# A separate order of work for the first six halves, and one more layer norm whose deviations come from ScalarE's root

**Trace summary.** How to read it: one execution, slowest core, us unless ns; L and a number is a source line. 1 busy time by engine, 2 the same in 40 slices (tenths; PEclk the granted TensorE clock), 3 DMA queues, 4 the chain that set the end, 5 groups by cost and what they waited for, 6 DMA issues and landing times. The chain is left out here.

```text
span 2356.8 us, 28748 instructions
## 1 busy us (share of the span) xinstructions
PE 2186.7 (93%) x8302; PEld 1196.5 (51%) x8302; DVE 2010.2 (85%) x4051; ACT 1684.4 (71%) x2574; POOL 1315.8 (56%) x1213
## 2 busy tenths in 40 slices
PE   6898999989999999999998999989999999988993
PEld 3444565546565555555554555444555545543441
DVE  4777899979999999999998888768788787789995
ACT  3778888878887888888887887845445445447664
POOL 4776788888831444444443333237627637647776
PEclk7999999999999999999999999989999999999997
DMA  4223546535544444444443343233223323254321
GB/s 127 99 95 133 173 143 197 181 121 199 178 134 165 155 144 156 148 159 154 161 161 137 141 150 138 97 118 100 84 84 106 88 85 113 83 165 123 98 79 53
DMA packets 220718, 307.94 MB, mean 131 GB/s; under 512 B 29476, under 2 KB 157210, under 8 KB 220306
## 3 DMA queue, kind: packets, MB, share of 16 engines
q1 hardware_dynamic: 187842, 255.66, 31.9%
q0 software_dynamic: 31360, 50.38, 7.8%
q10 hardware_dynamic: 1360, 0.07, 0.0%
HBM read 126.92 MB, written 180.36 MB: 130 GB/s over the span
## 5 line engine op out<-in xcount | busy, mean ns | idle before, releaser
L825 PE MATMUL pU<-hT,whT 128*128 128x512 f32 x1608 | 759.4, 606 | 42.9 <-ACT zS L1242 27.5
L825 PEld LDWEIGHTS pU<-hT,whT 128*128 128x128 f32 x1608 | 289.9, 193 | 343.8 <-issue 282.0
L1242 ACT ACTIVATE rS<-pU,brz 128x1024 f32<-128x1024 f32 (+2 forms) x309 | 288.9, 935 | 175.6 <-PE pU L1213 110.4
L1242 ACT ACTIVATE zS<-pU,brz 128x1024 f32<-128x1024 f32 (+2 forms) x309 | 286.3, 926 | 30.3 <-PE pU L825 16.7
L1706 DVE SCALAR_TENSOR_TENSOR rS<-pU,b,rS 128x1024 f32<-128x1024 f32 x183 | 233.2, 1274 | 73.1 <-PE pU L825 49.8
L636 POOL TENSOR_SCALAR rsP<-agP 128x16 f32<-128x16 f32 (+1 forms) x43 | 41.2, 959 | 422.4 <-DVE agP L1663 377.4
L825 PE MATMUL pU<-x1T,whT 128*128 128x512 f32 x588 | 273.0, 594 | 0.0
L1255 ACT ACTIVATE rS<-rS,b 128x1024 f32<-128x1024 f32 x183 | 209.5, 1145 | 57.9 <-DVE rS L1706 57.4
L1722 DVE TENSOR_TENSOR dS<-dS,zS 128x1024 f32<-128x1024 f32 x183 | 222.9, 1218 | 20.4 <-ACT zS L1242 7.6
L1597 ACT ACTIVATE rS<-rS,b 128x512 f32<-128x512 f32 (+1 forms) x126 | 90.0, 714 | 202.6 <-DVE rS L2144 162.4
L1733 DVE TENSOR_TENSOR hT<-dS,rS 128x1024 f32<-128x1024 f32 x183 | 223.4, 1221 | 3.4
(11 more groups left out here) (250 smaller groups left out, 4505.2 us busy)
## 6 DMA issues: line engine op xcount, KB each, us to landing
tx<-stg SPq DMA_DIRECT2D x147, 512.0 KB, 3.0
xr<-in_x_dram SPq DMA_DIRECT2D x49, 512.0 KB, 3.6
tx<-xn SPq DMA_DIRECT2D x49, 512.0 KB, 3.5
xf<-tx SPq DMA_DIRECT2D x36, 512.0 KB, 4.6
out_dram<-vO SPq DMA_DIRECT2D x36, 512.0 KB, 5.4
tx<-stg SPq DMA_DIRECT2D x72, 256.0 KB, 2.2
xr<-tx SPq DMA_DIRECT2D x26, 256.0 KB, 2.8
xd_d<-hE SPq DMA_DIRECT2D x12, 512.0 KB, 7.4
```

What stands on the lines that cost most here:

```text
L825: ins = nc.tensor.matmul(to[:, b * 512:(b + 1) * 512], whT[:, c * P:(c + 1) * P], h[:, b * 512:(b + 1) * 512], start=True, stop=True)
L1242: return nc.scalar.activation(to, of, ACT.Sigmoid, bias=bias)
```

**Timings so far.**

| what | value |
|---|---|
| median of the timed runs | 2357.42 us |
| the profiled execution: its time / its span | 2358.74 us / 2356.8 us |
| busy over the span: TensorE, VectorE, ScalarE, GpSimd | 93%, 85%, 71%, 56% |
| granted TensorE clock, mean of the span | 0.978 |
| granted clock in 140-160, 160-180, 180-200 us | 0.91, 1.00, 0.91 |
| busy in 180-200 us: TensorE, VectorE, ScalarE, GpSimd | 17.14, 13.48, 16.91, 15.12 us |

**Task.**

```python
# x: 50000 x 128 f32; 12500 edges (src, dst), sorted by dst
u  = layernorm(x + sigmoid(gcn(gcn(x, W1, b1), W2, b2)))    # gcn: with self loops, degree scaled
h  = u
for l in range(4):
    agg = segment_sum((h @ weight[l])[src], dst)
    gi, gh = agg @ w_ih.T + b_ih, h @ w_hh.T + b_hh
    r = sigmoid(gi_r + gh_r);  z = sigmoid(gi_z + gh_z)
    n = tanh(gi_n + r * gh_n)
    h = (1 - z) * n + z * h
out = layernorm(u + (h + u))
def layernorm(x): return (x - mean(x)) / sqrt(var(x) + 1e-5)
```

**Change tried.** The halves 0 to 5 get functions `first_half` of their own on ScalarE and VectorE, and TensorE has the transpose of step 1 ahead of its new-state product there. The list BY_TABLE goes from the units 1 to 6 to the units 1 to 6 and 14: unit 14 is normalized in half 13, and `grouped_half` has the three parts of the root path added for it, while GpSimd leaves that unit's `norms` out.

```diff
--- before.py
+++ after.py
@@ -260,7 +260,7 @@
         lnG = Norm("G", agG[:, :, :], rsG[:, :], nmG[:, :])
         eps_P, rstd_P, nmr_P = sem("eps_ready_P"), sem("rstd_ready_P"), sem("nmr_ready_P")
 
-        BY_TABLE = range(1, 7)
+        BY_TABLE = [c for c in range(1, max(FIRST) + 1) if c <= min(FIRST) - 1 or c - 1 in GROUPED and hop1(c - 1) is None]
         sdP = sb("sdP", [P, 2 * JD])
         sd_P = sem("sd_ready_P")
         eps_G, rstd_G, nmr_G = sem("eps_ready_G"), sem("rstd_ready_G"), sem("nmr_ready_G")
@@ -1020,8 +1020,8 @@
                     h = hT[(d - 1) % 2]
                     pe.wait_ge(h_ready, done(d - 1, 1))
                     reset(d, 1, h)
-                    new(d, 1, h)
-                if 1 <= d <= D:
+                    if d >= min(FIRST) - 1:
+                        new(d, 1, h)
                     if 2 <= d < KEPT + 2:
                         pe.wait_ge(v_ready, d - 1)
                     elif d + 1 < D:
@@ -1029,6 +1029,8 @@
                     else:
                         pe.wait_ge(e_ready[2], d - 1)
                     back(MU, h, JD, t_filled[1])
+                    if d < min(FIRST) - 1:
+                        new(d, 1, h)
                     update(d, 1, h)
 
 
@@ -1405,6 +1407,8 @@
                 staged(d, 2)
                 if k is not None:
                     own_rows(k, 0)
+                if d + 1 in BY_TABLE:
+                    deviations_P(d + 1)
                 tanh(d, 1)
                 turned(d + 2)
                 update(d, 1)
@@ -1427,7 +1431,52 @@
                 if k is not None:
                     own_rows(k, 1)
 
+            def first_half(d):
+                reset(d, 0)
+                if d >= 4:
+                    norm2(d - 4, 0)
+                    norm2(d - 4, 1)
+                tanh(d, 0)
+                update(d, 0)
+
+                if d:
+                    reset(d, 1)
+                    staged(d, 2)
+                deviations_P(d + 1)
+                if d:
+                    update(d, 1)
+                    tanh(d, 1)
+                turned(d + 2)
+
+                reset(d, 2)
+                k = hop1(d + 1)
+                if k is not None:
+                    messages(k, 0)
+                norm1(d + 1, 0)
+                staged(d, 1)
+                update(d, 2)
+                if k is not None:
+                    messages(k, 1)
+                norm1(d + 1, 1)
+                tanh(d, 2)
+
+                x1(d + 1)
+                if d:
+                    reset(d, 3)
+                if k is not None:
+                    own_rows(k, 0)
+                sig(d + 2)
+                if d:
+                    tanh(d, 3)
+                    update(d, 3)
+                    staged(d, 3)
+                if k is not None:
+                    own_rows(k, 1)
+
             for d in range(KEPT + 1):
+                if d < min(FIRST) - 1:
+                    first_half(d)
+                    continue
                 if d in GROUPED:
                     grouped_half(d)
                     continue
@@ -1673,7 +1722,7 @@
 
             def scales_P(c):
 
-                dve.wait_ge(sd_P, c)
+                dve.wait_ge(sd_P, BY_TABLE.index(c) + 1)
                 dve.wait_ge(xn_ready, c)
                 if c >= 5:
                     dve.wait_ge(o_ready, c - 4)
@@ -1901,10 +1950,14 @@
                 residual(d - 2)
                 moved(d, 0)
                 aggr(ln1, d + 1, JD, nmr_P, d + 1)
+                if d + 1 in BY_TABLE:
+                    variances_P(d + 1)
                 gated(d, 0)
 
                 gates_in(d, 1)
                 new_state(d, 0)
+                if d + 1 in BY_TABLE:
+                    scales_P(d + 1)
                 if k is not None:
                     zs_rows(k)
                 dve.wait_ge(v_ready, d - 1)
@@ -1931,8 +1984,50 @@
                 new_state(d, 3)
                 u(d + 2)
 
+            def first_half(d):
+                if d == 0:
+                    u(1)
+                gates_in(d, 0)
+                stats1(d + 1)
+                if d >= 2:
+                    residual(d - 2)
+                aggr(ln1, d + 1, JD, nmr_P, d + 1)
+                variances_P(d + 1)
+                moved(d, 0)
+                gated(d, 0)
+                new_state(d, 0)
+
+                if d:
+                    gates_in(d, 1)
+                scales_P(d + 1)
+                if d:
+                    moved(d, 1)
+                    gated(d, 1)
+                    new_state(d, 1)
+                if d >= 2:
+                    dve.wait_ge(v_ready, d - 1)
+                    stats(ln2, d - 2, vO[(d - 2) % 3], 0, JD, JD)
+
+                gates_in(d, 2)
+                moved(d, 2)
+                gated(d, 2)
+                if d >= 2:
+                    aggr(ln2, d - 2, JD, nmr_P, d + 2)
+
+                if d:
+                    gates_in(d, 3)
+                new_state(d, 2)
+                if d:
+                    moved(d, 3)
+                    gated(d, 3)
+                    new_state(d, 3)
+                u(d + 2)
+
             for d in range(KEPT + 1):
                 even, odd = d < D, 1 <= d <= D
+                if d < min(FIRST) - 1:
+                    first_half(d)
+                    continue
                 if d in GROUPED:
                     grouped_half(d)
                     if d == max(FIRST) - 1:
```

**Predicted.** No engine was full in the early halves: TensorE's stops and clock bound them; half 13 waited for GpSimd's scales. Early gains of 14 to 15 us plus 6 us made about 20 us: 2337 us, between 2324 and 2351.

**After the run.** New time over old: 0.9908, so faster.

The kernel after takes a median of 2335.64 us (2334.60 to 2336.05, 4 runs); the kernel before took 2357.40 us beside it (2355.49 to 2358.22, 4 runs). The ratio is 0.9908, with a 95% interval of 0.9891 to 0.9925. The two profiled executions have spans of 2356.8 and 2332.8 us.

A forecast was written before the change was run, and what follows sets the result against it.

The forecast's parts named there:

- TensorE's two stops and the clock bound the early halves: First six halves: TensorE stops 1.46 us for xT, 1.33 us for the reset sigmoid; the clock costs about 1.5 us more.
- The reset sigmoid comes 2 us earlier in the half: Early halves, ScalarE: same work and two table loads in new order bring the reset sigmoid about 2 us earlier.
- 3 us for each of four full halves: Early halves: each of the four full ones was counted as 3 us shorter.
- its own 3.5 us: Early halves: earlier sigmoid plus returned clock give some 3.5 us at the next VectorE product.
- 2 to 3 us for the first two halves: First two early halves: 2 to 3 us gained by both together.
- 6 us in half 13: Half without a group: normalization about 4 us earlier, TensorE gives back 2 to 3 us at x1; counted as 6 us.
- 2 to 3 us back at x1 from TensorE: Half without a group: TensorE, having stood less, gives back 2 to 3 us at x1.
- GpSimd drops one norm and follows: Half without a group: GpSimd does one norm less and follows the earlier pace; no separate size.
- Nothing later takes the time back: Later halves: the gained time isn't refilled, as GpSimd's issue paces the groups' halves, which start when early halves end.
- The strongest way to the other side: Early halves: new VectorE waits, 1 us each, and groups' gain only 2 us, ending at 2362 us; slower had chance 0.04.

**Why the prediction was right.**

The main cause of the outcome is the place of the square root in ScalarE's order of the halves 0 to 5, together with a transpose on TensorE that makes room for it: with all new orders but the root put back behind update and tanh, these halves took 195.95 us against 193.60 before and 177.73 with the root in its new place. The root with its two table loads of 1.28 us now fills time in which ScalarE would wait for the update product. Neither part does it alone: the transpose alone gained nothing (194.39 us), ScalarE's and VectorE's orders alone gained 4.6 us, both gained 15.9 us (15.7 us in the kernel with the whole change). TensorE's clock blurs these sums, for it fell in some halves and not in others of the same work. The halves in which it held compare cleanly: 33.00 us before, 32.68 with the root put back, 31.75 with TensorE's old order alone put back, 30.17 with both new. The second cause is half 13, 4.5 us, where the norm taken from GpSimd no longer makes ScalarE wait 6.35 us.

The forecast was 2337 us, 20 us less, and 21.8 us less were measured. Point by point:

- TensorE's two stops and the clock bound the early halves: right in kind. The two stops of 1.46 and 1.33 us became one of 0.49 us and a new one of 0.36 us ahead of it, and the twelve matmuls behind them went from 7.11 to 5.47 us. The forecast had put about 1.5 us of a half down to the clock, and that was too much: before the change half 5 had the same two stops and a clock that held (eight matmuls in 3.70 us), and it took 33.00 us where the three halves ahead of it took 33.8. ScalarE bound it then by a stop of 0.61 us. So about 0.85 us of the 3.7 us are the clock's, and 2.8 us came from the new orders.
- The reset sigmoid comes 2 us earlier in the half: 14.15 to 12.07 us, 2.1 us. VectorE's product behind it comes 3.5 us earlier: 20.82 to 17.05 us, 3.8 us.
- 3 us for each of four full halves: 3.66, 3.68, 3.71 and 2.83 us, 13.9 in place of 12. The forecast had cut its own 3.5 us without a row that asked for it; the fourth half falls short of the others because its clock had not fallen before.
- 2 to 3 us for the first two halves: 1.8 us. Half 1 gained 2.8 us, half 0 lost 1.0 us, and that loss is the clock's. With one and the same new order half 0 took 27.70, 27.86 and 27.90 us in traces in which its `first_layer` product took 3.46 to 3.52 us, and 25.71 us in a trace in which that product took 1.98 us. With the old order it took 26.88 or 26.89 us in three traces, with 1.98 us each time. So at one clock the new order gained 1.2 us there. Whether it makes the fall of the clock likelier isn't known; the old order shows none in three traces, the new one three in four.
- 6 us in half 13: 4.5 us. This term was mis-sized. It counted two table loads, and there were three, because the tanh came directly behind the root and the sigmoid after it. Normalization began 15.91 us into the half in place of 18.87, so 3.0 us earlier and not 4. It also counted 2 to 3 us back at x1 from TensorE; the copy to x1T began 25.01 us into the half in place of 29.23, so 1.2 us came back, for TensorE still stopped 1.25 and 2.34 us and took 8.02 us for twelve matmuls. With half 13's change alone they took 7.11 us behind the same stops and the gain was 5.4 us, so this term is 4.5 to 5.4 us by the clock. With the update sigmoid ahead of the tanh the half took 35.39 us in place of 37.91: then the gain is 7.0 us, above the forecast's 6.
- GpSimd drops one norm and follows: right, and it is what the gain in half 13 rests on. With the norm still on GpSimd but ahead of five gathers, half 13 fell to 33.04 us and half 14 rose to 42.33 us, so the pair gained 1 us and not 4.5. That GpSimd is full here is seen in the order of its work, not in its busy share.
- Nothing later takes the time back: right. The halves 6 to 12 took 240.24 us before and 240.23 after, the halves 15 to 35 took 661.73 and 661.78 us. One thing was close, though, and the forecast did not see it. Ahead of its first norm of the groups' part GpSimd had waited for VectorE, 17.05 us before. After, this wait is 1.02 us, in the timeline of GpSimd:

```profile
223.13 0.95 POOL L630 DMA_INDIRECT hE<-in_x_dram,dstI  x1 [0.30 <-issue]
225.09 1.15 POOL L636 TENSOR_SCALAR rsP<-agP 128x16 f32<-128x16 f32 x1 [1.02 <-DVE agP L1712]
```

  The gain of the early halves has used up GpSimd's lead, and by this row a further gain there of more than about 1 us would have met GpSimd's gathers; that is an estimate and was not tried.
- The strongest way to the other side, 1 us of new waits on VectorE in each early half, did not come: VectorE's waits in half 4 were 0.31, 0.39, 1.22 and 0.29 us, of which the first alone is new, where the wait for the product of step 2 had been 4.18 us.

The sum of the two places, 20.2 us, leaves 1.6 us of the measured 21.8. The spans of the two traces differ by 24.0 us; 2.9 us of that lie ahead of the first product, where the program is the same and TensorE's clock is not, and 0.9 us from half 36 on, for which no cause was found. What share the medians hold of it can't be told.

**What to carry to other kernels.**

An instruction with a table load on each side is to be put where its engine waits anyway, and the producer that ends this wait may have to move as well: here TensorE's order alone was worth nothing, ScalarE's and VectorE's alone 4.6 us, and both 15.9. Where a stall is ended by an engine that issues many small transfers, ask how much work it has over two or three stages before moving the work within its queue: moved, the stall turned up again one stage later, taken away, it was gone. And compare stages by marks in the trace rather than by the total: a start that scatters by 3 to 5 us hides what a stage shows. Then compare stages in which the clock did the same: here it changed stages of one order by 0.85 to 2.8 us.

**What the runs showed of the hardware.**

- A root costs ScalarE two or three table loads, by what follows it. Root, sigmoid, tanh: 2 loads of 1.28 us. Root, tanh, sigmoid: 3 loads, of which the last stood ahead of the sigmoid. Once a sigmoid had its set in, tanh and sigmoid followed each other without a load, as in the rest of these halves. The Trainium skill, page "ScalarE: Activation LUTs", section "Table sets: the hidden batching unit", lists tanh as a member of the sigmoid's set and of the exponential's, and asks to group calls by set. The traces agree with a tanh that is served from more than one set: the load ahead of it chose one without sigmoid, and which one the profile doesn't say. That section's example figure of about 2.7 us for a switch is not seen here: one load took 1.28 us, which is the load's own figure in the section "What ACT_TABLE_LOAD costs", and the next instruction began 0.01 us behind it, without the drain that this section adds.
- TensorE's clock can fall, or not, behind the same stops. Before the change stops of 1.46 to 1.51 and of 1.33 us stood in the halves 2 to 5. The halves 2 to 4 took 33.8 us (twelve matmuls in 7.11 us in the halves 3 and 4), and half 5 took 33.0 us, with eight matmuls in 3.70 us; with half 13's change alone half 4 took 33.0 us as well. With a stop of 2.08 us the next twelve matmuls took 7.01 us in one half and 5.48 in the next, and whole halves took 33.3 and 31.8 us in turn; with the root behind the tanh they took 35.5 and 32.7 us in turn. After the change no stop of the halves 2 to 5 was over 0.49 us, and all four took 30.16 or 30.17 us. What a fall of the clock cost depended on what else bound the half: 0.85, 1.6 and 2.8 us in these three orders.
- The same start reached its first product at 40.3 to 45.4 us in the traces of eight kernels that differ only behind it. The second unit's `first_layer` product took 1.98 us in the three early ones (40.3 to 41.5 us) and 3.3 to 3.8 us in the five late ones (43.0 to 45.4 us), near the half of the clock.
